# Normalised rows of the state moved from VectorE to ScalarE, in both fills and in the middle attention

## The chip, the cores and the metric

The kernel runs on one core of one Trainium2 chip. The core has five engines with instruction streams of their own: TensorE (PE in the profile, with PEld for its weight loads), VectorE (DVE), ScalarE (ACT), GpSimd (POOL) and SyncE (SP), which here only issues DMAs. They meet at semaphores: an instruction waits until a counter has reached a value, and counts another one up when it is done. Each engine works through its own instructions strictly in order.

The metric is the device time of one execution in microseconds. The kernel before takes 1632.49 us (median of 3 runs, 1631.92 to 1640.05).

## The reference

A macaron block on x of shape 8 x 512 x 128, in float32. `_layernorm` has no gain and no offset, and `ffn` is two layers of local attention and gated feed-forward:

```
x = x + 0.5 * ffn(_layernorm(x))       # first pass
x = x + attn(_layernorm(x))            # the middle: linear attention and an MLP
x = x + 0.5 * ffn(_layernorm(x))       # second pass, same weights as the first

# one layer of ffn, n = 512 tokens, 8 heads of 64, windows of 64
h = shift_token(x);  q, k, v = split(h @ wqkv)
q, k = rotary(l2norm(q) * qs), rotary(l2norm(k) * ks)
x = x + softmax(mask(8 q k^T)) v @ wo          # own window and the one before
h = layernorm(shift_token(x));  a, g = split(h @ w1 + b1)
x = x + (a * gelu(g)) @ w2 + b2
```

What the change touches is `_layernorm`: `(x - mean) / sqrt(var + 1e-5)` for each of the 8 x 512 rows, three times (for the two passes and for the middle). The result is the state that the two layers of a pass, or the attention of the middle, add to.

## The kernel before

Everything stays in on-chip memory. `X` holds the residual stream, `Y` the state that a pass works on: 8 sequences of 4 tiles, a tile being 128 rows (on the partitions) by 128 columns. A tile's normalised rows are one VectorE instruction in `rows` (L344): `Y = (X - mean) * rstd`, with mean and rstd a column each. Four such instructions, one sequence, are called a *set* here.

A pass (f = 0 first, f = 1 second) is 16 units, layer times sequence, in a software pipeline (`pipeline`): in iteration i the projections and the beginning of the attention of unit i stand beside the end of the attention of unit i-1 and the feed-forward part of unit i-2. Each iteration has four steps s = 0..3, one for each tile. Iterations 0 and 1 are written out (the *fill*), 2 to 14 are a loop, the rest is written out again.

One step in the names of the profile. TensorE computes K, Q and V of the tile (L691). ScalarE squares K and Q out of PSUM (`sq`, L915 and L917). VectorE turns K by the rope tables (`t`, `rot`: L1026, L1029), sums the squares (`ss`, L1062), later turns Q the same way. GpSimd adds the two halves of a turn (L1231) and multiplies by the inverse norms (L1240). TensorE transposes the turned tile of two steps before (L698), ScalarE copies `kT`, `qT` and `Vs`, TensorE writes mask and scores (L749 with four products, L758), VectorE takes the negated maxima (`nmax`, L1068), ScalarE the exponentials in eight pieces with their sums (`pr`, L908), VectorE the reciprocals (`rs`, L1104), GpSimd the products with them (L1258). TensorE transposes those (L705), VectorE and ScalarE copy `pT`, TensorE applies V (L823), ScalarE copies `oT` (L965), and TensorE applies wo (L798), which VectorE adds to `Y` (L1098).

The order of each engine is the order in which its code is written in `body`. On VectorE `others` stands last in a step, behind `rs`: in iteration 1 of the first pass it writes the sets of sequences 3 (s = 0), 4, 5 and then 6 and 7 (s = 3); sequence 2 is written in `after_first`, between iterations 0 and 1, and sequences 0 and 1 have their rows from `first_norm`. In the second pass sequence 0 is written ahead of the pipeline and `others` writes sequences 1 to 7 at the ends of steps 0 to 3 of iteration 0 and 0 to 2 of iteration 1. Each set counts `y_final` up, for which SyncE waits before it issues the DMAs that shift the state by one token into `yst`.

The middle attention (`middle_dve`, `middle_act`, `middle_pe`) runs over the 8 sequences in a loop of its own. `attention_in` writes doubly normalised rows for the next sequence, and the set of the state for the current one stands behind `bd` (L523, L524), to be added to when the output product comes (L519).

Of the kernel before, what the change touches and what calls it, by code (L numbers as in the profile page):

```python
# [27 lines left out]
P = 128  # L28
# [89 lines left out]
def build(nc, t, out):  # L118
    with ExitStack() as ctx:  # L119
# [3 lines left out]
        def sem(name):  # L123
            return ctx.enter_context(nc.semaphore(name))
# [87 lines left out]
        varA = sb("varA", [P, SEQS * TILES])  # L212
        rstdA = sb("rstdA", [P, SEQS * TILES])
        rstdB = sb("rstdB", [P, SEQS * TILES])
        tmpA = sb("tmpA", [P, 3, SEQS * TILES])
# [35 lines left out]
        b2_added, w2_ready, ff_evac = sem("b2_added"), sem("w2_ready"), sem("ff_evac")  # L251
        a_ln = sem("a_ln")

# [197 lines left out]
        def middle_act(act):  # L451
            def rows_out(ready, count, done):

                act.wait_ge(ready, count)
                nc.scalar.activation(n1T[:, :], ps[:, 0, :], ACT.Identity, bias=ab[:, :], scale=ag[:, :]).then_inc(done, 1)

            def attention(j, cur, nxt, prev):
                if cur:
                    act.wait_ge(pv, j + 1)
                    nc.scalar.copy(vA[:, :, 0:D], ps[:, 3, :].rearrange("p (t d) -> p t d", t=TILES)).then_inc(ev, 1)  # L460
                if prev:
                    act.wait_ge(pattT, j)
                    nc.scalar.copy(attT, ps[:, 4, :]).then_inc(eattT, 1)
                if nxt:
                    rows_out(pn1T, j + 2, en1T)
                if cur:
                    act.wait_ge(pqT, j + 1)
                    nc.scalar.copy(qpT, ps[:, 4, :]).then_inc(eqT, 1)

            def mlp(k, par, cur, nxt, prev):  # L470
                if cur:
                    for c in range(AFC):
                        act.wait_ge(pw1, AFC * k + c + 1)
                        nc.scalar.activation(hA[par][:, c, :], ps[:, 1 + c, :], ACT.Gelu, bias=ba1[:, c:c + 1]).then_inc(egelu, 1)
                if nxt:
                    rows_out(pn2T, k + 2, en2T)
                if prev:
                    act.wait_ge(aout, k)
                    nc.scalar.activation(out2, out2, ACT.Gelu).then_inc(eout, 1)

            rows_out(pn1T, 1, en1T)
            attention_steps(act, attention)
            nc.scalar.preload_act_table_set("gelu_and_others")
            rows_out(pn2T, 1, en2T)
            mlp_steps(act, mlp)
            nc.scalar.preload_act_table_set("natural_log_exp_and_others")

        def middle_dve(dve):
# [6 lines left out]
            def attention(j, cur, nxt, prev):  # L495
# [24 lines left out]
                if cur:  # L520

                    dve.wait_ge(pkv, j + 1)
                    nc.vector.tensor_tensor(bd[:, 0:P], ps[:, 5, 0:D], blockmask[:, 0:P], ALU.mult).then_inc(abd, 1)  # L523
                    nc.vector.tensor_scalar(bd[:, P:P + AH], blockmask[:, P:P + AH], ps[:, 5, D:D + 1], None, ALU.mult).then_inc(abd, 1)  # L524
                    rows(X, j, rstdA, lambda n: tile_of(Y, j, n), ay)
                if prev:
# [43 lines left out]
            dve.wait_ge(achain, c + 1)  # L570
            attention_in(0)
            attention_steps(dve, attention)

# [8 lines left out]
            ln_chain(dve, achain, c + 1 + CHAIN, st, m, v, ra, d, 1e-5)  # L582
            dve.wait_ge(achain, c + 1 + 2 * CHAIN)

        def shifted_rows(sp, dst, u, done):
# [289 lines left out]
        def _(act):  # L875
            def body(f, i, U0, U1, U2):
# [13 lines left out]
                for s in range(TILES):  # L890
# [75 lines left out]
                    if s == 1 and U2:  # L966
                        gelu(0, bV, 1)

            def state_rows(f, i):
# [13 lines left out]
            def after_first():  # L983
                act.wait_ge(late_in, 16 * LATE)
                for l in range(1, DEPTH):
                    split(l)
                act.wait_ge(cvec, 2)

            for f in range(2):
                state_rows(f, 0)  # L990
                pipeline(act, lambda i, *parts: body(f, i, *parts), {0: after_first} if f == 0 else {})
                if f == 0:
                    middle_act(act)
# [3 lines left out]
        def _(dve):  # L997
# [139 lines left out]
            def after_first():  # L1137
# [14 lines left out]
                for l in range(1, DEPTH):  # L1152
                    rope_tables(l)
                first_rows(0, 2)

            def others(f, i, s):

                if f == 0 and i == 0:
# [7 lines left out]
                    if s == 3:  # L1166
# [3 lines left out]
                        dve.wait_ge(achain, CHAIN0)  # L1170
                elif f == 0:
                    for j in range(3 + s, 4 + s if s < 3 else SEQS):
                        first_rows(f, j)
                elif TILES * i + s + 1 < SEQS:
                    first_rows(f, TILES * i + s + 1)

            def first_norm(n):
# [4 lines left out]
                dve.sem_inc(y_final, 1)  # L1182

            def first_rows(f, j):

                rows(X, j, rstdA, lambda n: tile_of(Y, j, n), a_ln)
                dve.wait_ge(a_ln, TILES * (SEQS * f + j + 1))
                dve.sem_inc(y_final, 1)


# [17 lines left out]
            for f in range(2):  # L1208
                if f == 1:
                    first_rows(1, 0)  # L1210
                    state_rest(1, 0)
# [124 lines left out]
```

## Time and profile before

| | |
|---|---|
| median of 3 runs | 1632.49 us |
| profiled execution, its own time | 1633.45 us |
| its span, first to last instruction | 1631.7 us |
| busy: PE, PEld | 1424.7 us (87%), 1101.0 us (67%) |
| busy: DVE, ACT, POOL | 1150.1 (70%), 1140.0 (70%), 952.5 us (58%) |
| mean granted TensorE clock | 0.954 |

The span falls into stages: loads and the first pass's iteration 0 up to about 53 us, preparation of tables, iteration 1 from about 65 us, the loop and the drain of the first pass to about 750 us, the middle attention at 757 to 834 us, the middle MLP to 911 us, and the second pass to the end, with its fill at 912 to 1000 us. The busy shares are means over stages whose limits differ; in a fill or in the middle they say little, and the rows in the order of time are what is read there. A row of a timeline gives the start and the duration; what stands in brackets is how long its engine had been idle before it, and what ended that.

### The profile page before, as it was taken

To read this page: it belongs to the slowest core of one execution; us is meant where nothing else is said; L and a number is where in the kernel's file an instruction comes from. 1 tells how busy PE (TensorE), PEld (TensorE's weight loads), DVE (VectorE), ACT (ScalarE), POOL (GpSimd) and SP (SyncE) were. 2 spreads that over 40 slices of the span, in tenths; PEclk is the share of its full clock that TensorE was granted. 3 is DMA by queue.
4 is the path that set the end of the run, shared out by engine and by line. 5 is a ranking of instruction groups with operands and counts; after the bars stand their busy time and mean duration, and the time that the engine had idled before them with its cause. 6 is when DMAs were issued, how large, how long until landed. Compare 5 with 4: busy or idle time off the path is not lost. (4 is left out here: it accounts for less than half of the span.)

```text
span 1631.7 us, 43575 instructions
## 1 busy us (share of the span) xinstructions
PE 1424.7 (87%) x15128; PEld 1101.0 (67%) x15128; DVE 1150.1 (70%) x2380; ACT 1140.0 (70%) x3509; POOL 952.5 (58%) x838
## 2 busy tenths in 40 slices
PE   4669999999999999945869478999999999999984
PEld 2557777777777777734847357777777777777762
DVE  6997777777777777635745698777777777777752
ACT  2558888888888888832225267888888888888872
POOL 3456777777777777710000156777777777777761
PEclk8799999999999999977979789999999999999998
DMA  5111111111111111100000111111111111111111
GB/s 206 24 42 26 45 45 47 47 46 46 45 45 45 44 44 41 36 15 1 0 1 1 23 30 46 45 44 44 44 44 44 44 44 44 44 44 44 38 30 67
DMA packets 94277, 67.46 MB, mean 41 GB/s; under 512 B 73232, under 2 KB 73360, under 8 KB 94096
## 3 DMA queue, kind: packets, MB, share of 16 engines
q1 hardware_dynamic: 94224, 66.76, 15.8%
q8 instruction: 32, 0.52, 0.1%
q14 instruction: 21, 0.17, 0.0%
HBM read 7.34 MB, written 2.10 MB: 6 GB/s over the span
## 5 line engine op out<-in xcount | busy, mean ns | idle before, releaser
L1231 POOL TENSOR_TENSOR rot<-t,rot 128x512 f32<-128x512 f32 x256 | 327.3, 1279 | 189.4 <-DVE rot L1029 189.4
L1240 POOL TENSOR_TENSOR rot<-rot,rn 128x1024 f32<-128x1024 f32 x128 | 244.4, 1909 | 290.5 <-DVE rn L1048 283.8
L908 ACT ACTIVATE pr<-ps,nmax 128x128 f32<-128x128 f32 x1024 | 360.6, 377 | 67.6 <-DVE nmax L1068 67.6
L1258 POOL TENSOR_TENSOR pr<-pr,rs 128x512 f32<-128x512 f32 x256 | 261.1, 1041 | 86.7 <-DVE rs L1104 86.7
L1026 DVE TENSOR_TENSOR t<-ps,ropeL 128x512 f32<-128x512 f32 x256 | 175.2, 685 | 81.1 <-ACT sq L915 71.1
L691 PE MATMUL ps<-wqkv_hi,hT_hi 128*128 (+1 forms) x384 | 201.3, 524 | 30.2 <-DVE rot L1029 15.4
L908 ACT ACTIVATION_READ_ACCUMULATOR pr<-ps,nmax 128x1 f32 x1024 | 222.2, 217 | 0.0
L679 PE MATMUL ps<-h2T,w 128*128 128x512 f32 (+1 forms) x384 | 205.0, 631 | 16.5 <-ACT h2T L951 6.5
L1068 DVE TENSOR_REDUCE nmax<-ps 128x8 f32<-128x1024 f32 x128 | 156.3, 1221 | 42.4 <-PE ps L758 38.7
L823 PE MATMUL ps<-pT,Vm 128*64 128x64 f32 x2048 | 137.0, 232 | 44.7 <-DVE pT L1053 40.9
L1029 DVE TENSOR_TENSOR rot<-ps,ropeL 128x512 f32<-128x512 f32 x256 | 174.0, 680 | 0.0
L1010 DVE SCALAR_TENSOR_TENSOR yT<-ps,cols,gS 128x512 f32<-128x512 f32 (+1 forms) x96 | 71.6, 746 | 132.5 <-PE ps L679 130.1
L691 PE MATMUL ps<-wqkv_hi,hT_lo 128*128 (+1 forms) x384 | 157.2, 409 | 0.0
L691 PE MATMUL ps<-wqkv_lo,hT_hi 128*128 (+1 forms) x384 | 156.6, 408 | 0.0
L823 PEld LDWEIGHTS ps<-pT,Vm 128*64 128x64 f32 x2048 | 111.4, 140 | 64.4 <-issue 57.3
L1062 DVE TENSOR_REDUCE ss<-sq 128x16 f32<-128x1024 f32 x128 | 154.7, 1209 | 0.0
L698 PEld LDWEIGHTS ps<-ids,rot 128*128 128x128 f32 x1024 | 122.1, 145 | 40.4 <-POOL rot L1240 14.3
L698 PE MATMUL ps<-ids,rot 128*128 128x128 f32 x1024 | 143.7, 280 | 6.4 <-POOL rot L1240 4.8
L758 PE MATMUL ps<-kT,qT 64*64 64x128 f32 x4096 | 138.3, 273 | 8.0 <-ACT qT L923 7.7
L705 PE MATMUL ps<-ids,pr 128*128 128x128 f32 x1024 | 144.7, 279 | 0.0
L798 PE MATMUL ps<-wo,oT 128*128 (+1 forms) x1024 | 136.4, 276 | 3.1 <-DVE hT_lo L1111 3.1
L705 PEld LDWEIGHTS ps<-ids,pr 128*128 128x128 f32 x1024 | 111.7, 141 | 38.6 <-issue 33.8
(150 smaller groups left out, 2870.0 us busy)
## 6 DMA issues: line engine op xcount, KB each, us to landing
Vm<-Vs SPq DMA_DIRECT2D x224, 128.0 KB, 2.4
w<-w1all SPq DMA_DIRECT2D x32, 341.0 KB, 2.6
yst<-Y SPq DMA_DIRECT2D x32, 128.0 KB
h<-Y SPq DMA_DIRECT2D x32, 128.0 KB
yst<-Y SPq DMA_DIRECT2D x32, 112.0 KB
h<-Y SPq DMA_DIRECT2D x32, 112.0 KB
out<-X SPq DMA_DIRECT2D x8, 256.0 KB, 2.0
Y<-in_wqkv SPq DMA_DIRECT2D x2, 768.0 KB, 8.1
```

What stands on the lines that cost most here:

```text
L679: nc.tensor.matmul(bank[0:rows, :], w1[:, h * HID + off:h * HID + off + rows], h2T[:, :], start=True, stop=True).then_inc(w1_ready, 1)
L691: mm = nc.tensor.matmul((bQ, bK, bV)[n], h[:, s * P:(s + 1) * P], w[:, layer, n * INNER:(n + 1) * INNER].rearrange("p a n -> p (a n)"), st ...
L698: mm = nc.tensor.transpose(bT[n][:, c * P:(c + 1) * P], rot[:, ts, n, c * P:(c + 1) * P], eye[:, :])
L705: mm = nc.tensor.transpose(bT[b][:, n * P:(n + 1) * P], pr[:, tp % 2, 4 * b + n, :], eye[:, :])
L823: mm = nc.tensor.matmul(bT[0][head, pair * P + w * WINDOW:pair * P + (w + 1) * WINDOW], (Vs if w else Vm)[:, tp, pair * P + h * DH:pair * ...
L908: e = nc.scalar.activation(pr[:, ts % 2, b, :], bS[h][:, pair * P:(pair + 1) * P], ACT.Exp, bias=nmax[:, 4 * h + pair:4 * h + pair + 1], a ...
L1026: nc.vector.tensor_tensor(t1[:, n, :, :], bank.rearrange("p (h d) -> p h d", h=HEADS), cosines.unsqueeze(1).to_broadcast([P, HEADS, DH]), ...
L1029: nc.vector.tensor_tensor(rot[:, s, n, :].rearrange("p (h c d) -> p h c d", h=HEADS, c=2), bank.rearrange("p (h c d) -> p h c d", h=HEADS, ...
L1068: nc.vector.tensor_reduce(nmax[:, :], bS2, AX.X, ALU.max, negate=True).then_inc(nmax_ready, 1)
L1231: nc.gpsimd.tensor_tensor(rot[:, s, n, :], t1[:, n, :, :].rearrange("p h d -> p (h d)"), rot[:, s, n, :], ALU.add).then_inc(added[n], 1)
L1240: nc.gpsimd.tensor_tensor(both, both, rn[:, tn // 2, (tn % 2) * 2 * HEADS:(tn % 2 + 1) * 2 * HEADS] .unsqueeze(2).to_broadcast([P, 2 * HEA ...
L1258: nc.gpsimd.tensor_tensor(p4, p4, rs[:, 4 * b:4 * b + 4].unsqueeze(2).to_broadcast([P, 4, P]), ALU.mult).then_inc(pn_done, 1)
```

## The change

VectorE now computes `shiftA = -mean * rstd` with one small instruction after each of the three chains of statistics that a moved set depends on. The rows are then `Identity(rstd * X + shiftA)`, one ScalarE activation for each tile, with scale and bias a column each (`scaled_rows`). The activation tables that are loaded in the fills and in the middle attention are used for Identity there already.

On ScalarE a set of the fills stands behind the copy of `oT` that ends the step (or behind the last instruction of the step where there is no `oT`), and ahead of the first `sq` of the next one; sequence 2 of the first pass stands behind the wait for `cvec`, sequence 0 of the second ahead of `state_rows`. In the middle it stands behind the copy of `qpT`. ScalarE also counts `y_final` up, after it has waited for the set. 22 sets are moved: 6 and 8 in the fills, 8 in the middle.

```diff
@@ middle_act, attention
                     nc.scalar.copy(qpT, ps[:, 4, :]).then_inc(eqT, 1)
+                    act.wait_ge(shiftA_set, 2)
+                    scaled_rows(act, j, ay)
+        def shifts(lo):
+            nc.vector.scalar_tensor_tensor(shiftA[:, lo:], meanA[:, lo:], -1.0, rstdA[:, lo:], ALU.mult, ALU.mult).then_inc(shiftA_set, 1)
+        def scaled_rows(act, j, done):
+            for n in range(TILES):
+                nc.scalar.activation(tile_of(Y, j, n), tile_of(X, j, n), ACT.Identity, bias=col_of(shiftA, j, n),
+                                     scale=col_of(rstdA, j, n)).then_inc(done, 1)
@@ middle_dve
-                    rows(X, j, rstdA, lambda n: tile_of(Y, j, n), ay)
...
             attention_in(0)
+            shifts(0)
             attention_steps(dve, attention)
...
             dve.wait_ge(achain, c + 1 + 2 * CHAIN)
+            shifts(0)
@@ scalar, end of a step of body
+                    if f == 0 and isinstance(i, int) and i == 1:
+                        for j in range(3 + s, 4 + s if s < 3 else SEQS):
+                            first_rows(0, j)
+                    elif f == 1 and isinstance(i, int) and i < 2 and TILES * i + s + 1 < SEQS:
+                        first_rows(1, TILES * i + s + 1)
+            def first_rows(f, j):
+                act.wait_ge(shiftA_set, 1 if f == 0 else 3)
+                scaled_rows(act, j, a_ln)
+                act.wait_ge(a_ln, TILES * (SEQS * f + j + 1))
+                act.sem_inc(y_final, 1)
@@ scalar
                 act.wait_ge(cvec, 2)
+                first_rows(0, 2)
             for f in range(2):
+                if f == 1:
+                    first_rows(1, 0)
                 state_rows(f, 0)
@@ vector, others: the calls of first_rows are gone, and with s == 3, f == 0, i == 0
                         dve.wait_ge(achain, CHAIN0)
+                        shifts(lo)
```

VectorE in the first pass, iteration 1, from the end of step 1 (`rtmp` and `rn` are the inverse norms) to the maxima of step 2. Before:

```order
L1046 SCALAR_TENSOR_TENSOR rtmp<-rtmp,ss 128x32 [waits norm_step]
L1048 SCALAR_TENSOR_TENSOR rn<-rtmp,rn 128x32 [waits norm_step]
L1104 RECIPROCAL rs<-sums 128x8 [waits pn_done,exp_done]
L347 TENSOR_SCALAR Y<-X,meanA,rstdA 128x128 x4
L1026 TENSOR_TENSOR t<-ps,ropeL 128x512 [waits a_ln,added1,sq_done1]
L1029 TENSOR_TENSOR rot<-ps,ropeL 128x512
L1062 TENSOR_REDUCE ss<-sq 128x16 [waits sq_done0]
L1068 TENSOR_REDUCE nmax<-ps 128x8 [waits s_ready]
```

The set of sequence 4 is gone from between `rs` and `t`, as at the ends of the other steps. ScalarE over the same end of step 1 and beginning of step 2 (`oT` the attention's output, `sq` the squares of K and then Q). Before:

```order
L908 ACTIVATE pr,sums<-ps,nmax 128x128 x3
L965 COPY oT<-ps 128x512 [waits o_ready]
L915 ACTIVATE sq<-ps 128x512 [waits ss_done,k_ready]
L917 ACTIVATE sq<-ps 128x512 [waits q_ready]
L920 COPY kT<-ps 128x4x128 [waits kT_ready]
L923 COPY qT<-ps 128x512 [waits qT_ready]
L930 COPY Vs<-ps 128x512 [waits vm_in3,v_ready]
```

And in the changed kernel, whose lines have other numbers:

```order
L922 ACTIVATE pr,sums<-ps,nmax 128x128 x3
L979 COPY oT<-ps 128x512 [waits o_ready]
L498 ACTIVATE Y<-X,shiftA,rstdA 128x128 [waits shiftA_set]
L498 ACTIVATE Y<-X,shiftA,rstdA 128x128 x3
L929 ACTIVATE sq<-ps 128x512 [waits a_ln,ss_done,k_ready]
L931 ACTIVATE sq<-ps 128x512 [waits q_ready]
L934 COPY kT<-ps 128x4x128 [waits kT_ready]
L937 COPY qT<-ps 128x512 [waits qT_ready]
L944 COPY Vs<-ps 128x512 [waits vm_in3,v_ready]
```

The set now stands between `oT` and the `sq` of the next step, and that `sq` also waits for the set's own completion (`a_ln`). In the loop of the middle attention ScalarE has, in the changed kernel (an ISA row fills registers with addresses; `vA` is V, `hn` the attention transposed, `h2T` the rows transposed, `pT` the turned queries):

```order
L461 COPY vA<-ps 128x4x128 [waits pv]
L464 COPY hn<-ps 128x512 [waits pattT]
L455 REGISTER_ALU
L456 ACTIVATE h2T<-ps,cols 128x512 [waits pn1T]
L469 COPY pT<-ps 128x512 [waits pqT]
L498 ISA [waits shiftA_set]
L498 ISA
L498 ACTIVATE Y<-X,shiftA,rstdA 128x128
L498 ISA x2
L498 ACTIVATE Y<-X,shiftA,rstdA 128x128
```

Two more such tiles follow, and then the loop's next `vA`. TensorE's, GpSimd's and SyncE's instructions and their order are the same in both kernels.

## Rows read from the trace of the kernel before

**Rows 1.** Rows of L347 alone by stretch: busy us (count), clock, DMA share, GB/s.

```profile
67.00:118.40 51.40, 22.25 (x24) 0.90 0.17 40
757.00:834.00 77.00, 17.77 (x64) 0.90 0.00 0
911.00:912.50 1.50, 1.11 (x4) 0.50 0.00 0
922.00:1000.00 78.00, 26.18 (x28) 0.84 0.12 28
```

**Rows 2.** Timeline of DVE, second fill, iteration 1, step 1: start, duration, idle before.

```profile
965.23 0.20 DVE L1104 RECIPROCAL rs<-sums 128x8 f32<-128x8 f32 x1 [0.97 <-ACT pr L908]
965.35 3.51 DVE L347 TENSOR_SCALAR Y<-X,meanA,rstdA 128x128 f32<-128x128 f32 x4
969.09 0.69 DVE L1026 TENSOR_TENSOR t<-ps,ropeL 128x512 f32<-128x512 f32 x1 [0.23 <-DVE Y L347]
...
971.63 1.22 DVE L1068 TENSOR_REDUCE nmax<-ps 128x8 f32<-128x1024 f32 x1
```

**Rows 3.** Timeline of ACT over the same step.

```profile
965.05 0.62 ACT L965 COPY oT<-ps 128x512 f32<-128x512 f32 x1
965.51 0.66 ACT L915 ACTIVATE sq<-ps 128x512 f32<-128x512 f32 x1
...
966.94 0.67 ACT L923 COPY qT<-ps 128x512 f32<-128x512 f32 x1
```

**Rows 4.** Timeline of DVE: first and last rs of the compared steps, both fills.

```profile
76.78 0.20 DVE L1104 RECIPROCAL rs<-sums 128x8 f32<-128x8 f32 x1 [0.98 <-ACT pr L908]
...
110.22 0.19 DVE L1104 RECIPROCAL rs<-sums 128x8 f32<-128x8 f32 x1
...
125.02 0.20 DVE L1104 RECIPROCAL rs<-sums 128x8 f32<-128x8 f32 x1
...
943.83 0.20 DVE L1104 RECIPROCAL rs<-sums 128x8 f32<-128x8 f32 x1 [1.77 <-ACT pr L908]
...
999.04 0.20 DVE L1104 RECIPROCAL rs<-sums 128x8 f32<-128x8 f32 x1
```

**Rows 5.** Timeline of ACT and DVE, second fill's end, a step without a set.

```profile
1001.42 0.61 ACT L923 COPY qT<-ps 128x512 f32<-128x512 f32 x1
...
1004.82 0.37 ACT L908 ACTIVATE pr<-ps,nmax 128x128 f32<-128x128 f32 x1
...
1007.76 0.20 DVE L1104 RECIPROCAL rs<-sums 128x8 f32<-128x8 f32 x1
```

**Rows 6.** Timeline of the loop: ACT's normalised rows beside GpSimd at work.

```profile
653.55 2.04 POOL L1258 TENSOR_TENSOR pr<-pr,rs 128x512 f32<-128x512 f32 x2
...
654.77 1.75 ACT L945 ACTIVATE hn<-h,shift,rstd 128x128 f32<-128x128 f32 x4
```

**Rows 7.** Timeline of the second fill, iteration 0, steps 0 to 2.

```profile
924.01 0.59 ACT L930 COPY Vs<-ps 128x512 f32<-128x512 f32 x1 [0.53 <-PE ps L691]
...
928.15 0.69 DVE L1026 TENSOR_TENSOR t<-ps,ropeL 128x512 f32<-128x512 f32 x1 [0.23 <-DVE Y L347]
...
937.84 1.04 PE L758 MATMUL ps<-kT,qT 64*64 64x128 f32 x32
...
939.65 1.22 DVE L1068 TENSOR_REDUCE nmax<-ps 128x8 f32<-128x1024 f32 x1
```

**Rows 8.** Timeline of ACT ahead of the first fill's iteration 1.

```profile
66.66 0.60 ACT L915 ACTIVATE sq<-ps 128x512 f32<-128x512 f32 x1 [11.79 <-issue]
```

**Rows 9.** Timeline of one turn of the middle attention's loop.

```profile
787.38 0.69 DVE L504 TENSOR_TENSOR pT<-ps,aden 128x256 f32<-128x256 f32 x2
...
788.78 0.60 PE L396 MATMUL ps<-ids,pT 128*128 128x128 f32 x4
...
788.98 0.59 ACT L460 COPY vA<-ps 128x512 f32<-128x512 f32 x1 [4.77 <-PE ps L390]
```

More of the change, by code:

```diff
@@ L213, in build @@
         rstdA = sb("rstdA", [P, SEQS * TILES])
+        shiftA = sb("shiftA", [P, SEQS * TILES])
         rstdB = sb("rstdB", [P, SEQS * TILES])
@@ L251, in build @@
         b2_added, w2_ready, ff_evac = sem("b2_added"), sem("w2_ready"), sem("ff_evac")
-        a_ln = sem("a_ln")
+        a_ln, shiftA_set = sem("a_ln"), sem("shiftA_set")
         ax1, astat, achain, an1, ay, aqk, abd, aden_done, aatt, aadd, an2, aout, ares, afin = (
@@ L1153, in after_first @@
                     rope_tables(l)
-                first_rows(0, 2)
             def others(f, i, s):
@@ L1170, in others @@
                         dve.wait_ge(achain, CHAIN0)
[L1171 to L1175, printed above, removed]
+                        shifts(lo)
             def first_norm(n):
@@ L1181, in first_norm @@
                 dve.wait_ge(a_ln, TILES * (n + 1))
[L1182 to L1187, printed above, removed]
                 dve.sem_inc(y_final, 1)
@@ L1209, in _ @@
                 if f == 1:
-                    first_rows(1, 0)
                     state_rest(1, 0)
```

## The prediction

> **What bounds the kernel now.** I read, in this order, the busy shares of the page, the line of the moved rows cut by stretch, and then timelines of single steps, because the question is what each step waits for last. The busy shares leave it open. Cut by stretch, a set of four rows on VectorE costs 1.11 us at 911 us, where GpSimd is idle, and 17.77 / 64 = 0.28 us a row in the middle attention; in the first fill it is 22.25 / 6 = 3.7 us, in the second 26.18 / 7 = 3.7 us [rows 1]. The reader is to see that the same instruction is more than three times as long exactly where GpSimd works.
>
> Next, whether a set stands on the path. In the step from 965.23, `rs` is followed by the set, which ends at 968.86, and `t` of the next step starts 0.23 us behind it. `nmax` follows from there, and only then can ScalarE take its exponentials [rows 2]. ScalarE had the squares that `t` needs ready at 965.51 + 0.66 = 966.17 and `qT`, the last copy before the scores, at 967.61, and then waited [rows 3]. So in the fills VectorE sets the step, and its set is 3 to 4 us of it. The step of each fill can be read from one `rs` to the next: three steps with a set from 76.78 to 110.22 (33.44 us), one with two sets from 110.22 to 125.02 (14.80 us), and five with a set from 943.83 to 999.04 (55.21 us) [rows 4]. The step after 999.04 has no set and takes 8.72 us [rows 5].
>
> **The change part by part.** *The set leaves VectorE in the fills.* It does not vanish. It goes to ScalarE between `oT` and the `sq` that `t` waits for, so ScalarE is late next. The new step, from `rs` to `rs`: `oT` starts 0.18 us ahead of `rs`, its successor 0.46 later [rows 2, 3]; then the set; from the start of `sq` to the end of `qT` 2.10 us (965.51 to 967.61) [rows 3]; from the end of `qT` to the first exponential 2.79 us (1002.03 to 1004.82), through scores, maxima and a copy of `pT`; and from there to `rs` 2.94 us [rows 5].
>
> The price of a set on ScalarE is not in the trace for these tiles. The nearest row is `hn`, the same activation on the same shape with the same two column operands, four of them in 1.75 us while GpSimd multiplies [rows 6]. The ends are 1.11 us (VectorE undisturbed) and 3.74 us (VectorE in the fill) [rows 1]. I take 1.75, the row of the same engine and operation. That gives -0.18 + 0.46 + 1.75 + 2.10 + 2.79 + 2.94 = 9.86 us.
>
> - Second fill, 943.83 to 999.04: the first of the five steps has no `oT` (-0.46), so 9.40 + 4 x 9.86 = 48.8 instead of 55.2. Gain 6.4.
> - First fill, 76.78 to 110.22: 3 x 9.86 = 29.6 instead of 33.4. Gain 3.9.
> - First fill, 110.22 to 125.02: a second set, 1.75, and some 0.2 for the wait between the two (as the 0.23 behind the set in rows 2), 11.8 instead of 14.8. Gain 3.0.
> - Second fill, before 943.83: in step 0 ScalarE's set starts behind `Vs` at 924.60, ends at 926.35, and with a `sq` of 0.6 `t` could start at 926.95 instead of 928.15, 1.2 earlier; the norms, GpSimd's multiplication, the turn and the scores follow it. At step 2 `nmax` starts at 939.65 though the scores end at 938.88, since the sets had made VectorE late; that 0.75 goes too [rows 7]. Gain 2.0.
>
> *Sequence 2 of the first pass.* ScalarE has idled 11.79 us when it takes the first `sq` of iteration 1 [rows 8], and the set stands in that gap behind `cvec`. On VectorE the set leaves. TensorE's projections follow the same `cvec`, and I count nothing; the bounds are 0 and one fill set, 3.7.
>
> *The middle attention.* ScalarE idles 4.77 us ahead of `vA` in each turn of the loop, and the set of 1.75 fits. On VectorE the set goes, but what it delayed was not late: the quotients end at 788.07 and TensorE, busy with the next projections, takes them at 788.78 [rows 9]. Zero; at the end of the loop, where nothing is projected any more, up to one set of 1.1 may come back. If register work made the set longer than 4.77, more than 2.5 times `hn`, the loop would lose; I see no row near that.
>
> *The shifts.* Three small VectorE instructions, about 0.2 each (as `rs` with 0.20, rows 2). Two stand on the path: ahead of `cvec` (0.2 lost) and ahead of the second pass. There the set of sequence 0 is on the path as well and becomes 1.75 - 1.11 = 0.64 dearer, with some 0.1 for the hand-over to another engine: 0.95 lost. SyncE's shifting DMAs of that state start as much later; those of the other sequences only earlier.
>
> Sum: 6.4 + 3.9 + 3.0 + 2.0 - 0.2 - 0.95 = 14.1 us. The profiled execution took 1633.45, so 1619.3; it is 0.96 above the median of the runs, so 1618.3 as a median. The loops behind the fills start earlier and are the same.
>
> One rule speaks against the change. Undisturbed, a set is 1.11 us on VectorE [rows 1] and 1.75 on ScalarE [rows 6]. The Trainium skill, "ScalarE: Activation LUTs", section "Rules for kernel authors", says the same in general: additions and multiplications belong on VectorE. The trace agrees where GpSimd is idle and not in the fills, where the set is 3.7 there [rows 1]; it is the first of the rivals below.
>
> **The rivals.** *Rows are simply dearer.* If a set's length in the fills were a matter of waiting that some other instruction of VectorE then takes over, what remains is 0.64 for each of 22 sets: 14 us, and 1633.45 - 0.96 + 14 = 1646.5. Against it: `t` follows the set and there is no other row-sized work in a step that GpSimd stretches [rows 2].
>
> *ScalarE's set is stretched as VectorE's is* (the slower side). Place: between `oT` and `sq` in the fills. Price: 3.74 - 1.75 = 2.0 for each of the 11 sets in the sum (5 + 3 + 2 and one ahead of them): 22 us, 1640. It decides from 1.75 + 14.1 / 11 = 3.0 us a set. For it: VectorE shows such a stretch in that place. Against it: `hn` took 1.75 while GpSimd was multiplying [rows 6]. The Trainium skill, "SBUF — State Buffer", section "Who interferes with whom", has ScalarE on ports of its own and only VectorE sharing a pair with GpSimd; by that rule the set stays at 1.75, and the trace agrees with `hn`.
>
> *TensorE becomes late.* The granted clock of the second fill is 0.84 on the mean [rows 1], so some of the work runs at 1.2 GHz. My 2.10 and 2.79 come from steps in which scores took 1.04 us [rows 7]. If at four of the nine steps the scores, the transposes and the turns take twice that, an estimated 2.5 each, 10 us are given back: 1628. For it: the clock follows what TensorE did just before, and the gaps move. Against it: the gaps become shorter.
>
> *More comes free.* The set of sequence 2 counts after all (2.8, between its bounds), and the end of the middle attention gives 1.1: 1614.
>
> *Nothing happens*: the sets are covered and `t` waits for something just behind them. 1632. Against it are the 3 us between the squares being ready and `t` [rows 2, 3].
>
> **How the numbers follow.** Forecast 0.70, with a range of its own of 1613 to 1625; more free 0.10; TensorE late 0.11; stretched 0.04; dearer 0.01; nothing 0.04. A measurement of this kernel can tell about 0.5% from no change, 8.2 us, so faster means below 1624.3. The forecast gives 0.67 of its 0.70 to faster (its range ends just beyond that line), and with "more free" that makes 0.77. The same: 0.03 + 0.11 + 0.04 = 0.18. Slower: 0.05. The range from 1610 to 1628 holds the forecast, the case below it and the case of a late TensorE.
>
> **What would show it.** In the changed profile, rows of `Y` from X on ScalarE in sets of about 1.75 us, in the fills as in the middle. `t` starts behind `sq` on ScalarE and no longer behind a set, and `rs` follows `rs` in about 9.9 us with one set and 11.8 with two. VectorE has gaps ahead of `t`. The turn of the middle attention is as before, and the second pass starts 0.95 us later after its chain. It is wrong if the steps stay at 11 us (another engine was late just behind VectorE), if sets on ScalarE are over 3 us, or if the loops change their period, of which nothing here tells.

## The result, and the profile after

Over 12 runs of each the median went from 1637.08 to 1629.63 us, a ratio of 0.9948 (95% interval 0.9932 to 0.9965). A second set of runs (11 against 22) gave 1622.95 against 1635.33, 0.9933 (0.9908 to 0.9957). The change makes the kernel faster, by 7 to 12 us. Forecast were 14.1 us and 1618.3, in a range from 1610 to 1628, so the forecast was wrong. The profiled execution of the changed kernel took 1619.95 us. That is 13.5 less than the one of before, and 9.7 less than the median of its own kernel. Much of what follows is about this gap.

The page of the changed kernel: the span, and per engine the busy time, its share of the span and the instructions.

```profile
span 1618.2 us, 43578 instructions
PE 1424.4 (88%) x15128; PEld 1098.6 (68%) x15128; DVE 1095.5 (68%) x2295; ACT 1174.2 (73%) x3597; POOL 952.2 (59%) x838
```

The sets went to ScalarE at the expected price. Its moved rows alone, by stretch (busy us with the count, granted clock, DMA share, GB/s), where [rows 1] has those of VectorE:

```profile
67.00:112.00 45.00, 8.39 (x20) 0.93 0.13 29
757.00:834.00 77.00, 13.21 (x32) 0.94 0.00 0
914.00:992.00 78.00, 11.71 (x28) 0.85 0.16 36
```

Four rows are 8.39 / 5 = 1.68 us in the first fill, 1.65 in the middle attention and 11.71 / 7 = 1.67 in the second fill. They are not stretched beside GpSimd as VectorE's were. The steps of the second fill, from `rs` to `rs`, answer to [rows 4]:

```profile
935.50 0.20 DVE L1133 RECIPROCAL rs<-sums 128x8 f32<-128x8 f32 x1 [1.78 <-ACT pr L922]
945.77 0.20 DVE L1133 RECIPROCAL rs<-sums 128x8 f32<-128x8 f32 x1 [1.05 <-ACT pr L922]
955.70 0.20 DVE L1133 RECIPROCAL rs<-sums 128x8 f32<-128x8 f32 x1 [1.19 <-ACT pr L922]
...
986.59 0.20 DVE L1133 RECIPROCAL rs<-sums 128x8 f32<-128x8 f32 x1 [0.78 <-ACT pr L922]
```

Five steps take 51.1 us instead of 55.2. The forecast was 48.8. One step of the first fill shows both what came as forecast and what didn't; ScalarE, VectorE and TensorE in the order of time:

```profile
76.24 0.20 DVE L1133 RECIPROCAL rs<-sums 128x8 f32<-128x8 f32 x1 [1.17 <-ACT pr L922]
76.52 1.70 ACT L498 ACTIVATE Y<-X,shiftA,rstdA 128x128 f32<-128x128 f32 x4
78.39 0.60 ACT L929 ACTIVATE sq<-ps 128x512 f32<-128x512 f32 x1 [0.17 <-ACT Y L498]
79.02 0.69 DVE L1055 TENSOR_TENSOR t<-ps,ropeL 128x512 f32<-128x512 f32 x1 [2.58 <-ACT sq L929]
80.59 1.99 PE L772 MATMUL ps<-kT,qT 64*64 64x128 f32 x32 [2.11 <-ACT qT L937]
82.50 1.68 PE L719 MATMUL ps<-ids,pr 128*128 128x128 f32 x8
...
87.23 0.20 DVE L1133 RECIPROCAL rs<-sums 128x8 f32<-128x8 f32 x1 [0.21 <-ACT pr L922]
```

`t` now waits 2.58 us for the squares, which stand behind the set on ScalarE, as forecast. But the scores take 1.99 us, where [rows 7] has 1.04: TensorE had idled 2.11 us for `qT` and ran them at 1.2 GHz for the most part (granted clock 0.56 from 80.59 to 84.18 us). The step is 10.99 us, not 9.86. The step with two sets, from the `rs` at 107.12 to the one at 119.85, took 12.73 us for a forecast 11.8, in the same way (eight transposes of L719 in 1.96 us).

### The profile page after: what moved, and what is told of

It is laid out like the page before. It is cut to its first block and busy times, and to the rows that moved or that the text cites. A ratio compares the mean times of both kernels' runs of the same rounds, so it can differ in the third digit from the quotient of the medians.

```text
span 1618.2 us, 43578 instructions
## 1 busy us (share of the span) xinstructions
PE 1424.4 (88%) x15128; PEld 1098.6 (68%) x15128; DVE 1095.5 (68%) x2295; ACT 1174.2 (73%) x3597; POOL 952.2 (59%) x838
## 5 line engine op out<-in xcount | busy, mean ns | idle before, releaser
L922 ACT ACTIVATE pr<-ps,nmax 128x128 f32<-128x128 f32 x1024 | 361.8, 379 | 51.9 <-DVE nmax L1097 51.9
L719 PE MATMUL ps<-ids,pr 128*128 128x128 f32 x1024 | 149.0, 285 | 0.0
L772 PEld LDWEIGHTS ps<-kT,qT 64*64 64x64 f32 x4096 | 117.1, 134 | 39.4 <-issue 32.9
L719 PEld LDWEIGHTS ps<-ids,pr 128*128 128x128 f32 x1024 | 115.2, 144 | 39.5 <-issue 34.6
```

What stands on the lines that cost most here:

```text
L719: mm = nc.tensor.transpose(bT[b][:, n * P:(n + 1) * P], pr[:, tp % 2, 4 * b + n, :], eye[:, :])
L772: mm = nc.tensor.matmul(bS[h][toks, pair * P:(pair + 1) * P], qT[head, pair, toks], kT[head, pair, ts * P + w * WINDOW:ts * P + w * WINDOW ...
L922: e = nc.scalar.activation(pr[:, ts % 2, b, :], bS[h][:, pair * P:(pair + 1) * P], ACT.Exp, bias=nmax[:, 4 * h + pair:4 * h + pair + 1], a ...
```

## The experiments

### Where executions of one kernel differ

Both kernels were traced again and again, unchanged: eight executions of the kernel before (1630.6 to 1636.6 us) and six of the changed one (1620.0 to 1631.4).

> The kernel before once more, one execution with its trace. Its runs lie between 1631.8 and 1643.0 us at granted clocks from 0.956 down to 0.943. Theory 1: the longer executions hold stretches at 1.2 GHz that the shorter ones don't, in the loops, the drain at the end or the middle attention; if this execution is a longer one, its trace by stretches of 50 us shows where, against the profile of before. Theory 2, for a part of it: at the start VectorE's first set of rows takes 1.1 us where it comes ahead of GpSimd's 3.4 us subtraction of the weights and 4.3 us where the weights landed earlier and the two lie side by side; the first rs is then at 44.5 or at 47.5 us, 3 us of spread by itself.

> The changed kernel once more, word for word, for the size of the difference and for the trace of another execution. Its runs so far lie between 1619.95 and 1630.84 us and the longer ones have the lower granted clock (0.949 against 0.956 and 0.959). Theory: the fills gain the same in every execution (steps with a set 9.9 to 10.3 us from rs to rs, 12.7 with two), and what makes an execution longer is time at 1.2 GHz in stretches that the change does not touch, the loops; the ratio to the kernel before is 0.993 to 0.996. Rival: the lower clock is in the fills, where ScalarE now keeps TensorE waiting; then a longer execution shows fill steps of 11 us and more.

> The changed kernel once more, one execution with its trace, for the same question: where a longer execution (up to 1634 us, clock down to 0.946) loses against the traced ones of 1619.95 and 1622.67 us. Theory 1: stretches at 1.2 GHz outside the fills (loops, middle attention, drain). Rival: in the fills, whose steps are then 11 us and more. Theory 2 on the start as above: first rs at 44.5 or at 47.5 us.

> The changed kernel, one more execution with its trace. The four traced so far have loops of the same length and differ in four places: the first fill (step from s = 0 to s = 1 10.1 or 11.0 us, the two-set step 11.85 or 12.6), the second fill (943.83 to 999.04 of before: 49.3 or 51.0), and behind the last rs (49.9 to 53.8 us). Theory: a longer execution differs in these places and in the middle attention, where TensorE has a lower granted clock, and not in the loops. Rival: the loops take longer in it, some us over 1000 us, and the lower clock is there.

> The kernel before, one more execution with its trace. The two traced so far have 48.4 and 51.1 us behind the last rs and fills of the same length to 0.1 us. Theory: the same places vary as in the changed kernel (the part behind the last rs 48 to 54 us, the middle attention), so a longer execution of it needs no cause in its rows. Rival: its fills are steady and its end too, 48 to 51 us, and it is the change that made the end longer (49.9 to 53.8 us).

> The kernel before, a further execution with its trace. In the changed kernel the stretch from the last rs of the first pass to the first hT_hi of the second took 220.1 to 220.3 us in four traces and 227.4 in one, of an execution 7 to 12 us longer than the others. The three traces of the kernel before have 219.5 to 220.1, but none of them is of one of its executions at 1639 to 1643 us. Theory: the two lengths are there in the kernel before too, so an execution of 1639 us or more has a stretch of 226 to 228 us in this place, and one below 1637 has 220. Rival: the kernel before always has 220, its longer executions lose elsewhere (fills or end), and the long stretch is a cost of the change that hits part of its executions.

> The changed kernel, a sixth execution with its trace. Theory: its time follows from three lengths, the middle stretch (220 or 227 us), the second fill (58.0 to 59.8) and the part behind the last rs (49.9 to 53.9); with the loops 562.7 to 563.8 and 573.0 to 575.4 it is 1620 to 1626 us with a short middle stretch and 1628 to 1635 with a long one. Rival: a time outside these bounds, lost in the loops or the fills.

All lengths below come from the starts of `rs`, one for each of 128 steps, and of the first `hT_hi` of the second pass, in us. The first two rows are means, with the extremes in brackets; the others are one trace each. "Behind pass 1" is from the 64th `rs` to that `hT_hi`; the loops are the 8th to the 64th and the 71st to the 128th `rs`.

| kernel | to 3rd `rs` | first fill (3rd to 8th) | behind pass 1 | `hT_hi` to 65th `rs` | second fill (65th to 71st) | loops | behind last `rs` |
|---|---|---|---|---|---|---|---|
| before, 8 traces | 76.9 | 59.0 (58.3-59.4) | 219.8 (219.5-220.2) | 25.3 | 64.6 (63.9-66.4) | 1137.1 | 49.8 (48.3-51.1) |
| changed, 6 traces | 76.4 | 52.3 (51.5-52.5) | 221.5 (220.1-227.4) | 23.7 | 59.2 (58.0-59.8) | 1137.0 | 52.0 (49.8-53.9) |
| middle only | 76.1 | 59.0 | 219.3 | 25.3 | 63.7 | 1136.4 | 49.6 |
| VectorE, ahead of `rs` | 79.7 | 47.1 | 219.8 | 25.3 | 56.5 | 1137.7 | 48.3 |
| early sets | 79.5 | 47.9 | 221.6 | 26.9 | 51.9 | 1136.4 | 50.0 |
| spread sets | 75.6 | 46.8 | 225.9 | 24.5 | 52.6 | 1136.8 | 48.3 |
| spread, 3 us later | 78.6 | 46.8 | 225.8 | 24.5 | 52.6 | 1139.1 | 53.9 |
| changed, with memsets ahead | 81.8 | 51.5 | 227.8 | 23.5 | 58.8 | 1139.1 | 49.6 |

The fills and the start of the second pass gained 6.7 + 1.6 + 5.4 = 13.7 us on the mean. That is near the forecast sum, though not term by term (see below). The stretches behind pass 1 and behind the last `rs` took 1.6 and 2.3 us more; with 0.6 us from the start and the loops, the difference that is left is 10.4 us.

The execution of 1631.44 us shows what a long stretch is. TensorE from the 64th `rs` to the first `vA` of the middle attention, and from the last `rs` to the end (length; busy us with the count; granted clock, DMA share, GB/s), and the copy of the last `ff` of the first pass; first the profiled execution of 1619.95 us:

```profile
691.57:760.24 68.67, 30.82 (x152) 0.73 0.03 9
1568.30:1618.20 49.90, 24.85 (x130) 0.81 0.16 55
...
740.96 0.59 ACT L971 COPY ff<-ps 128x512 f32<-128x512 f32 x1 [5.50 <-PE ps L797]
```

and then the one of 1631.44 us, whose 64th `rs` came at the same time (691.52 instead of 691.57):

```profile
691.52:766.14 74.62, 37.19 (x152) 0.64 0.03 9
1575.70:1629.60 53.90, 28.95 (x130) 0.69 0.14 51
...
746.84 0.59 ACT L971 COPY ff<-ps 128x512 f32<-128x512 f32 x1 [8.57 <-PE ps L797]
```

The same 152 instructions keep TensorE busy for 6.4 us longer at a lower clock, the stretch is 6.0 us longer, and the copy comes 5.9 us later. No moved set lies there; it is the drain of the first pass. At the end the same 130 instructions keep it busy for 4.1 us longer. In the rows of the execution of 1619.95 us:

```profile
1607.05 0.75 DVE L1039 SCALAR_TENSOR_TENSOR yT<-ps,cols,gS 128x512 f32<-128x512 f32 x1 [2.04 <-PE ps L693]
1609.78 2.94 PE L797 MATMUL ps<-w,yT 128*128 128x128 f32 x24 [0.84 <-DVE yT L1039]
```

and in the one of 1631.44 us:

```profile
1615.68 0.75 DVE L1039 SCALAR_TENSOR_TENSOR yT<-ps,cols,gS 128x512 f32<-128x512 f32 x1 [3.80 <-PE ps L693]
1619.33 4.88 PE L797 MATMUL ps<-w,yT 128*128 128x128 f32 x24 [0.84 <-DVE yT L1039]
```

VectorE waits 3.80 us instead of 2.04 for the products, and the same 24 matmuls take 4.88 us instead of 2.94: 1.2 GHz against 2.4 for part of them.

All 20 traces, of every kernel in the table, fit this. From the 64th `rs` to the first `vA` sixteen take 67.8 to 70.1 us at a granted clock of 0.70 to 0.73; four (this one and the last three rows of the table) take 73.1 to 74.9 us at 0.64 or 0.65. Behind the last `rs` fourteen take 48.3 to 50.0 us at 0.79 to 0.84, two 51.1 us at 0.73 and 0.76, and four 53.8 or 53.9 us at 0.69. So how long TensorE stays at 1.2 GHz in a drain makes its length; why it stays there longer in some executions is not shown.

So a theory of mine fell: I had expected that longer executions lose in the loops. In the changed kernel the loops vary by 3 us; the drains behind the two passes vary by 7 and 4.

The last of these traces was to tell whether the kernel before has the long stretch as well.

> Once more the kernel before with its trace; the six traced executions lie between 1630.6 and 1636.6 us and none is one of its longer ones (1639 to 1643). Theory: one of those has 226 to 228 us from the last rs of the first pass to the first hT_hi of the second. Rival: that stretch is 220 us in it too. An execution below 1637 us decides nothing and has 220 by both.

None of its eight traced executions was one of its long ones (1639 to 1643 us, 8 of 22 runs), so this stays open. For a property of both kernels speaks that both have two groups of runs, some 7 us apart (in the second set 14 runs of before at 1631.8 to 1637.3 and 8 from 1639.5 on; in the first set 5 of the changed kernel up to 1627.3 and 7 from 1629.4 on), and that the long group has the lower mean granted clock in both (0.946 against 0.952 for before, 0.950 against 0.956 for the changed kernel). One rival is untested: the runs were made on several chips, and the only two long stretches behind pass 1 of the changed kernel, with and without memsets, come from one chip, on which no other execution of it was traced. The chip alone doesn't decide, for the spread sets had the long stretch on another chip, and the kernel before a short one on this one.

### TensorE's clock within a fill step

The third trace of the changed kernel (1623.93 us) settles the step that was 1.1 us too long. The same instructions, the same wait for `qT`:

```profile
75.83 0.20 DVE L1133 RECIPROCAL rs<-sums 128x8 f32<-128x8 f32 x1 [1.16 <-ACT pr L922]
80.18 1.10 PE L772 MATMUL ps<-kT,qT 64*64 64x128 f32 x32 [2.11 <-ACT qT L937]
81.21 1.09 PE L719 MATMUL ps<-ids,pr 128*128 128x128 f32 x8
85.93 0.20 DVE L1133 RECIPROCAL rs<-sums 128x8 f32<-128x8 f32 x1 [0.21 <-ACT pr L922]
```

Here the granted clock is 1.00 through the whole step (0.84 in the other), the scores ran at 2.4 GHz, and the step took 10.10 us instead of 10.99. The step with two sets took 11.85 (forecast 11.8), the steps of the second fill 9.45, 9.92, 10.10, 9.93 and 9.93 (forecast 9.40 and four of 9.86). So the sum of the step was right to 0.25 us, for a TensorE at 2.4 GHz. In the other executions three or four of the steps are 0.7 to 0.9 us longer, and in each of them the granted clock falls.

### The middle attention alone

```diff
-                    rows(X, j, rstdA, lambda n: tile_of(Y, j, n), ay)     # VectorE, middle
+                    scaled_rows(act, j, ay)                               # ScalarE, middle
...   # first_rows of both fills stays on VectorE
```

> The fills as in the kernel before, with their rows on VectorE; only the eight sets of the middle attention, and the one shift instruction that they need, are on ScalarE. The theory of the sum: the quotients of the loop were not late, so the turn keeps its length and the time is that of the kernel before within 2 us, the fill steps again 10.7 to 14.8 us. Rival A: the end of the loop gives up to one set back, 1.1 us faster. Rival B: a good part of what the changed kernel gained (12.0 us between the fastest runs of the two) came from the middle attention and the loops behind it; then this kernel is 4 us or more under the one before.

The ratio to the kernel before is 0.9998 (0.9979 to 1.0016). The fills are those of before, and the stretch with the middle attention has 219.3 us. The turn of the loop is 8.11 us in both kernels (from one copy of `vA` to the next); ScalarE's idle time ahead of that copy went from 4.77 us [rows 9] to 3.22. So 8 of the 22 moved sets are worth nothing that these runs can show, as forecast, and the fills carry the gain.

### What made a set long on VectorE

```diff
+                    if isinstance(i, int) and i < 2:
+                        sets(f, i, s)                  # on VectorE, ahead of the wait for rs
...
-                elif f == 0:                           # the same sets, behind rs
```

> The kernel before, its sets of both fills still on VectorE, but placed ahead of the wait for the exponentials' sums (in front of rs instead of behind it), where GpSimd has not yet been released to its next multiplication. It asks what made a set 3.7 us long. Theory: GpSimd's work beside it; where GpSimd is idle (the even sequences of a tile) a set falls to about 1.1 us, and the time to that of the changed kernel or below, 8 to 14 us under the kernel before. Rival: the set is long in the fills for another reason (its operands, the DMA traffic, what stands ahead of it); then it stays at 3.5 us or more wherever it stands, and the time is within 4 us of the kernel before.

This is the kernel before with its sets on VectorE. The median is 1619.11 us, ratio 0.9914 (0.9879 to 0.9948), at least as good as moving them to ScalarE: 16.2 us under the kernel before, for 8 to 14 expected. One set of its second fill, with the instruction of GpSimd beside it:

```profile
951.89 1.28 POOL L1236 TENSOR_TENSOR rot<-t,rot 128x512 f32<-128x512 f32 x1
952.25 1.77 DVE L347 TENSOR_SCALAR Y<-X,meanA,rstdA 128x128 f32<-128x128 f32 x4
954.25 0.20 DVE L1106 RECIPROCAL rs<-sums 128x8 f32<-128x8 f32 x1 [0.23 <-DVE Y L347]
```

GpSimd's addition ends at 953.17, the set 0.85 us later, which is three rows of 0.28. In the kernel before, GpSimd worked without a pause beside the set; its last three rows are listed once more, one by one:

```profile
954.54 3.95 DVE L347 TENSOR_SCALAR Y<-X,meanA,rstdA 128x128 f32<-128x128 f32 x4
955.14 1.27 POOL L1231 TENSOR_TENSOR rot<-t,rot 128x512 f32<-128x512 f32 x1
956.37 2.04 POOL L1258 TENSOR_TENSOR pr<-pr,rs 128x512 f32<-128x512 f32 x2
958.36 1.29 POOL L1231 TENSOR_TENSOR rot<-t,rot 128x512 f32<-128x512 f32 x1
...
955.18 1.31 DVE L347 TENSOR_SCALAR Y<-X,meanA,rstdA 128x128 f32<-128x128 f32 x1
956.41 1.07 DVE L347 TENSOR_SCALAR Y<-X,meanA,rstdA 128x128 f32<-128x128 f32 x1
957.41 1.08 DVE L347 TENSOR_SCALAR Y<-X,meanA,rstdA 128x128 f32<-128x128 f32 x1
```

GpSimd's instructions end at 956.41, 957.41 and 958.41, and VectorE's rows at 956.49, 957.48 and 958.49, 0.07 or 0.08 us behind them. So VectorE's row isn't slow beside GpSimd: it waits until the instruction that it meets is through, and by then GpSimd's next one is at work, which the next row waits out. While GpSimd works without a pause, VectorE gets through one row for each of its instructions; the fourth row ended although another addition had begun at 958.36. My number was off: I expected 1.1 us where GpSimd is idle. Of the twelve sets that were moved ahead, the three with no GpSimd instruction beside them took that; the others took 1.8 to 4.6 us. Together the twelve fell from 45.6 to 28.6 us. The run doesn't separate this from a second effect: ahead of `rs` VectorE waits for the exponentials in some steps anyway (0.97 us in [rows 2]), and a set there fills that wait.

### Better places for the sets

On ScalarE the sets can stand where it idles instead of ahead of the squares:

```diff
+SETS_AT = {(0, 1, 0): (3,), (0, 1, 1): (4, 5), (0, 1, 2): (6,),
+           (1, 0, 0): (1, 2), (1, 0, 1): (3, 4), (1, 0, 2): (5,), (1, 1, 0): (6,), (1, 1, 1): (7,)}
...
                         nc.scalar.copy(Vs[:, s, :], bV).then_inc(v_evac, 1)
+                    if isinstance(i, int):
+                        for j in SETS_AT.get((f, i, s), ()):
+                            first_rows(f, j)
```

> The changed kernel with the sets of both fills moved on ScalarE: not between oT and the squares that t waits for, but behind the copy of V of an earlier step, where ScalarE idles until the exponentials; where a step would have had one set some now have two, and one set (sequence 7 of the first fill) stays at the end of its step. Theory: the set of 1.70 us leaves the path, t waits for GpSimd or for VectorE itself, and a step comes to the 8.7 us of the step without a set; over nine steps some 1.1 us each, 8 to 12 us under the changed kernel. Rival A: the sets delay the exponentials or kT and qT by as much as they free, and the time is that of the changed kernel within 2 us. Rival B: scores at 1.2 GHz behind a TensorE that idles eat half of it, 4 to 6 us.

The median is 1613.33 us, ratio 0.9867 (0.9843 to 0.9892), the best here, and 9.6 us under the changed kernel of the same set of runs, for 8 to 12 expected. A step of its second fill, where the set (1.75 us from 958.18) has left the way to the squares:

```profile
955.52 0.20 DVE L1135 RECIPROCAL rs<-sums 128x8 f32<-128x8 f32 x1 [0.98 <-ACT pr L924]
956.49 0.69 DVE L1057 TENSOR_TENSOR t<-ps,ropeL 128x512 f32<-128x512 f32 x1 [0.77 <-ACT sq L931]
958.18 1.75 ACT L500 ACTIVATE Y<-X,shiftA,rstdA 128x128 f32<-128x128 f32 x4
963.81 0.20 DVE L1135 RECIPROCAL rs<-sums 128x8 f32<-128x8 f32 x1 [0.21 <-ACT pr L924]
```

`t` waits 0.77 us and the step is 8.29. The second fill is 51.9 us instead of 59.2, but `hT_hi` to the 65th `rs` costs 3.3 more, behind two sets in a row. Spreading them was to bring that back, together with an order at the start that the next section explains:

```diff
+SETS_AT = {(0, 1, 0): (3,), (0, 1, 1): (4,), (0, 1, 2): (5,), (0, 1, 3): (6,),
+           (1, 0, 1): (1,), (1, 0, 2): (2, 3), (1, 0, 3): (4,), (1, 1, 0): (5,), (1, 1, 1): (6,), (1, 1, 2): (7,)}
...
+            pool.wait_ge(y_final, 1)      # GpSimd, ahead of its first subtraction
             split(0)
```

> From the kernel with the early sets, two edits. The sets of both fills stay behind the copy of V but are spread: one to a step where there were two in a row (first fill 3, 4, 5, 6 and then 7; second fill none in the first step, then 1, then 2 and 3 where ScalarE waits 2.5 us for TensorE anyway, then 4 to 7 one by one). And GpSimd waits for VectorE's very first set before it subtracts the weights at the start. Theory: with two sets in a row 3.4 us of ScalarE delayed the squares of the first step of the second fill (first rs 3.2 us later than with one set in the changed kernel), which comes back, and the fill steps with two sets (10.1 to 10.4 us) come to 9.6 us or less: 3 to 5 us; the start always has its first rs at 44.5 us, which saves 3.1 us in the executions that had it at 47.5. Together 1605 to 1611 us. Rival A: GpSimd's later subtraction delays the first projections as much as the set did, so the start stays at 47.5. Rival B: the steps are held by TensorE at 1.2 GHz, not by ScalarE, and spreading the sets changes nothing, 1613.

In its trace the third `rs` comes at 75.6 us, the first fill takes 46.8 and the 65th `rs` follows `hT_hi` in 24.5. Yet the median is 1614.09, ratio 0.9876 (0.9854 to 0.9898), no better, where 1605 to 1611 were expected. Part of what it saved it lost behind pass 1, 225.9 us instead of 221.6. Does that come from the moment at which this stretch begins? Eight memsets at the start shifted everything by 3 us.

> The kernel with the sets spread, and eight memsets of VectorE on a tile not yet in use, one behind the other, ahead of its first set: some 3 us are lost at the start and nothing else is changed. In its trace without them the stretch from the last rs of the first pass to the first hT_hi of the second took 225.9 us where five other traces had 219.5 to 220.3, with TensorE's granted clock at 0.58 from 700 to 750 us instead of 0.68 to 0.79. Theory: that stretch depends on when it starts, not on what the fills do; shifted by 3 us it takes 220 to 222 us and the time is 1609 to 1615 us, not more than without the memsets. Rival: the 5.8 us belong to the kernel; the stretch stays at 225 to 226 us and the time is 3 us above the one without them, 1616 to 1618.

The rival was right on the stretch. The 64th `rs` came at 688.23 us instead of 685.20, and it took 225.8. The median is 1618.74, 4.7 us later, of which some 2 us are seen in the kernel before too, between the two sets of runs; the ratio is 0.9893 (0.9870 to 0.9915). So a shift of 3 us didn't change the stretch in this kernel, by one trace of each; what keeps TensorE at 1.2 GHz there, and in some executions of the changed one, wasn't found. The same memsets in the changed kernel:

> The changed kernel with the same eight memsets ahead of VectorE's first set. Here GpSimd doesn't wait for that set, so the weights have landed before it and it should last until GpSimd's subtraction ends: the first rs at 47.5 us or a little later, and the set 3 us or longer instead of 1.1, unless its start has fallen behind the subtraction. Theory: lost time at the start goes into the end only together with the clock's changes: fills, middle attention and end differ by up to 2, 2 and 5 us from the kernel without the memsets, and the median is anywhere from 1 to 6 us above it. Rival: the end moves by just what the first rs moves, to 0.5 us.

Median 1633.54 us, 0.9972 (0.9952 to 0.9992): with 5.8 us lost at the start most of the gain is gone. In the traced execution the end did not just move by that, so the rival is out: it had 227.8 us behind pass 1 and 49.6 behind the last `rs`. But the first is 7.6 us over the profiled execution of the changed kernel, where the theory allowed 2.

## Why the prediction was wrong

**What held.** Sets of 1.65 to 1.70 us on ScalarE for a forecast 1.75; `t` behind the squares; the middle attention worth nothing; next to nothing from sequence 2 of the first pass (the third `rs` came 0.5 us earlier on the mean); the second pass starting later after its chain (220.3 us on the mean of the five traces without the long drain, instead of 219.8, so 0.4 for a forecast 0.95). The stretched rival (3.74 us a set) and the one of dearer rows are out. That ScalarE's rows aren't held beside GpSimd, which [rows 6] had for `hn`, was borne out for the sets. The Trainium skill, "SBUF — State Buffer", section "Who interferes with whom", says of GpSimd and of a VectorE instruction in a two-port mode, which `tensor_scalar` can enter, that whoever issues first gets the port pair they share for its whole instruction, and the other blocks. The traces agree: in the set shown above each of VectorE's last three rows ends 0.07 or 0.08 us behind the GpSimd instruction that it met.

**What failed first: the step from the profiled execution to the median.** The forecast was 11.3 us too low, 4.6 by its starting point and 6.7 by the gain. The prediction took 0.96 us between the profiled execution and the median, from three runs, and subtracted. Over 12 runs the median of before was 1637.08, not 1632.49, and 3.6 above its profiled execution; that of the changed kernel was 9.7 above its own. 1637.08 - 14.1 would have been 1623.0, inside the range. The median of the three runs lay in the lower part of a spread of 11 us, and the text had no term for that spread.

**What failed second: "the loops behind the fills start earlier and are the same".** The loops are (1137.1 and 1137.0 us). The drains between and behind them aren't, in either kernel. Counted at nothing, they gave back 1.6 and 2.3 us on the mean of the traces (0.4 of the 1.6 is the later start of the second pass, which had been counted). In the one traced execution of the long group the stretch behind pass 1 alone gives back 7. Of the 12 runs whose median counts, 7 are of the long group, but only one was traced, so how their missing 6.7 us are shared out is not shown. The rival of a late TensorE had the right engine and the wrong place: it priced four fill steps at 2.5 us each, where three or four cost 0.7 to 0.9 us each, and it named no drain. That its 1628 lies near the measured time is chance.

**Terms that were off but cancelled.** The five steps of the second fill gained 4.1 us in the profiled pair and 4.7 on the mean of the traces, not 6.4, and the first fill, from its 3rd to its 7th `rs`, 4.6 and 5.0, not 6.9, both by the steps at 1.2 GHz: in the trace without them the gains are 5.9 and 6.4. (The 5.4 us of the table hold a sixth step, without a set, which took 11.5 us instead of 8.7 in two traces of before; that is luck.) On the other side, the step behind the two sets went from 10.97 to 8.87 us, and the prediction had counted nothing there. In the kernel before, TensorE ran this step's projections at 1.2 GHz (0.63 us for a matmul of L691, 0.39 in the changed kernel), and `t` waited 1.91 us for the squares behind them instead of 0.88. What the start of the second pass brought was 1.6 for a forecast 2.0.

Not shown is whether the longer end (52.0 instead of 49.8 on the mean) belongs to the change: three of six traces have 53.8 or 53.9 us, none of eight before; of the kernels with the sets in better places three have 48.3 to 50.0 and one, the spread sets with memsets, 53.9.

## What to carry to other kernels

Ask of a stretched instruction what it waits for before moving it to another engine: here the same rows on the same engine, placed where less of GpSimd's work lay beside them and VectorE in part waited anyway, gave as much as moving them. Once moved, ask again where the new engine idles; the sets had been put on the path a second time, and taking them off it nearly doubled the gain (22.0 us against 12.4 in the same set of runs). And where a spread of 11 us stands against an effect of 14, trace several executions, take the starting point from many runs, and compare stretch by stretch: the fills agreed to 1 to 2.5 us among the traces of a kernel, while the median of the changed one moved by 6.7 between two sets of runs.

## What was not expected of the hardware

VectorE waits for GpSimd at the program's start too, and which of the two comes first is decided by the DMAs. In the changed kernel:

```profile
7.82 1.12 DVE L326 TENSOR_SCALAR Y<-X,mean,rstd 128x128 f32<-128x128 f32 x4
9.74 3.42 POOL L1294 TENSOR_TENSOR wqkv_lo<-Y,wqkv_hi 128x1536 fp32r<-128x1536 f32 x1 [9.29 <-ACT wqkv_hi L1002]
```

In the trace of the early sets the weights had landed about 1 us sooner:

```profile
7.85 4.25 DVE L328 TENSOR_SCALAR Y<-X,mean,rstd 128x128 f32<-128x128 f32 x4
8.61 3.42 POOL L1296 TENSOR_TENSOR wqkv_lo<-Y,wqkv_hi 128x1536 fp32r<-128x1536 f32 x1 [8.16 <-ACT wqkv_hi L1004]
```

The set ends at 12.10 us, GpSimd at 12.03, and the first `rs` came at 47.5 us instead of 44.3. One of the eight traces of the kernel before has it late too (46.8), with GpSimd starting at 8.62 us. So weights that arrive sooner cost 3 us here. The smallest victim is in the changed kernel with memsets, an instruction on four columns that otherwise takes 0.16 us:

```profile
9.48 3.42 POOL L1298 TENSOR_TENSOR wqkv_lo<-Y,wqkv_hi 128x1536 fp32r<-128x1536 f32 x1 [9.02 <-ACT wqkv_hi L1003]
9.59 3.32 DVE L114 SCALAR_TENSOR_TENSOR rstd<-ltmp,rstd 128x4 f32<-128x4 f32 x1
```

It started 0.11 us behind GpSimd's and ended 0.01 us behind it. A wait of GpSimd for VectorE's first set, as in the spread kernel, keeps the order. In that kernel's own trace the weights landed late and the order was right without it (first `rs` at 43.98 us); with the memsets it is seen at work, for GpSimd starts at 12.21 us, behind the set, and the first `rs` comes at 46.96 us instead of 50.16.
